# Products of constants into an unused PSUM bank, in TensorE's waits ahead of the second attention

### What does this kernel compute?

```python
x = x + _L0_xattn_ref(_layernorm(x), ctx_1024, ctx_1024, ...)      # 16 heads of 16
x = x + _L0_ffn_ref(_layernorm(x), ...)                            # top 2 of 8 experts, 3 layers each
x = x + _L1_xattn_ref(_layernorm(x), ctx_1024, itok_BxS_0_511, ...) # latent attention, rotated queries
x = x + _L1_ffn_ref(_layernorm(x), ...)                            # top 2 of 8 experts

# end of the first mixture of experts: one summed row v[e] for each expert
v = jnp.einsum('ebso,bse->eo', y, w_tok)
out = jnp.einsum('bse,eo->bso', ind, v)      # ind: which experts a token chose (0 or 1)
```

### What was edited?

A helper `fill` issues float32 products of `trig` with itself (128 rows by 128 columns of weights, 256 or 128 columns moving) into bank 7, columns 0 to 255, which nothing reads before it is written again. The program calls it in seven places: ahead of the wait for v (after the wait for the indicator, now first), after each of the eight pairs of 8-row products, after the last of them, after the transpose of the first tile, after its latent product, and in turn n = 0 ahead of the transposes of the softmax weights.

```diff
             last.then_inc(sB["v_ps"], 1)
+            pe.wait_ge(sB["ind_sb"], 1)
+
+            def fill(count, cols):
+                for _ in range(count):
+                    nc.tensor.matmul(ps[:, 7, 0:cols], trig[:, 0, 0:P], trig[:, 0, P:P + cols], start=True, stop=True)
+
+            fill(2, D)
             pe.wait_ge(sB["v_sb"], 2)
-            pe.wait_ge(sB["ind_sb"], 1)
             for k, m in enumerate(PAIRS):
...
                 last.then_inc(sB["o_ps"], 1)
+                fill(1, P)
+            fill(1, D)
...
             transpose_tile(0, 0)
+            fill(1, D)
             latents(0, 0)
+            fill(2, D)
             pe.wait_ge(sB["x2_ready"], NT // 2)
...
                     project(0)
+                if n == 0:
+                    fill(4, D)
                 if live(i, u):
                     transpose_weights(0)
```

### What does the profiler show before the change?

The page is one execution under the profiler, slowest core; times in us unless marked ns, Lnnn a source line. Parts: engine busy times, 40 slices in busy tenths (PEclk is TensorE's granted clock), DMA queues, the critical chain, the costliest instruction groups (busy, mean ns, idle before and its releaser), DMA issues.

```text
span 658.6 us, 13316 instructions
## 1 busy us (share of the span) xinstructions
PE 613.6 (93%) x4480; PEld 545.9 (83%) x4480; DVE 500.4 (76%) x1302; ACT 298.9 (45%) x1029; POOL 241.1 (37%) x338
## 2 busy tenths in 40 slices
PE   7589999999997999999988899999999988999996
PEld 6489888885986999999778789999999876888885
DVE  4857777773564779977477899899899866888885
ACT  1236565656433765755314534644545532232321
POOL 0521211223354335531024565554555652221211
PEclk9659999999597999999967999999999987999999
DMA  7991000022003111111400000000000000000000
GB/s 235 348 237 18 1 1 1 2 84 62 0 9 104 49 51 49 49 47 28 129 2 0 3 1 1 1 1 1 1 2 2 1 1 0 17 24 25 17 25 25
DMA packets 27464, 27.32 MB, mean 41 GB/s; under 512 B 8163, under 2 KB 25637, under 8 KB 27141
## 3 DMA queue, kind: packets, MB, share of 16 engines
q1 hardware_dynamic: 23413, 19.26, 9.7%
q0 software_dynamic: 1872, 5.11, 2.9%
q10 hardware_dynamic: 2112, 2.10, 1.0%
HBM read 22.27 MB, written 4.19 MB: 40 GB/s over the span
## 4 chain that ended last, share of the span: by engine, by line
PE 61%; DVE 25%; issue 5%; POOL 5%; DMA 3%; ACT 1%; SPq 0%; POOLq 0%; DVEq 0%; ACTq 0%
PE ps L1906 12%; PE ps L1725 11%; PE ps L1547 6%; PE ps L1732 5%; DVE turned L1280 4%; DVE pmax L1299 3%; DVE pc L1295 3%; POOL pc L584 3%; PE ps L1588 3%; PE ps L1505 2%; PE ps L1822 2%; DVE rot L1287 2%; PE ps L1680 2%; PE ps L1537 2%; DVE psm L1303 2%
## 5 line engine op out<-in xcount | busy, mean ns | idle before, releaser
L1725 PE MATMUL ps<-work,b 128*128 128x128 f32 x624 | 75.2, 282 | 0.1
L1725 PEld LDWEIGHTS ps<-work,b 128*128 128x128 f32 x624 | 73.8, 198 | 0.5 <-ACT work L787 0.3
L554 POOL DMA_INDIRECT lg_all<-xn_dram,tok_i x39 | 39.4, 1011 | 67.4 <-PE ps L1713 53.6
L787 ACT ACTIVATE work<-ps,bst 128x128 f32<-128x128 f32 x156 | 48.7, 363 | 27.6 <-PE ps L1725 27.6
L1280 DVE TENSOR_TENSOR turned<-ps,trig 128x512 f32<-128x512 f32 x64 | 42.6, 684 | 9.4 <-PE ps L1822 9.0
L1813 PE MATMUL ps<-vw_hi,pcT_hi 128*128 128x256 f32 (+1 forms) x160 | 47.6, 297 | 0.6 <-DVE pcT_lo L1318 0.6
L855 ACT ACTIVATE pc<-pc,pmax 128x77 f32<-128x77 f32 x128 | 44.1, 347 | 5.4 <-DVE pmax L1299 4.8
L1813 PE MATMUL ps<-vw_hi,pcT_lo 128*128 128x256 f32 (+1 forms) x160 | 45.9, 287 | 0.0
L1813 PE MATMUL ps<-vw_lo,pcT_hi 128*128 128x256 f32 (+1 forms) x160 | 45.7, 285 | 0.0
L1838 PE MATMUL ps<-krbd,rot 64*128 64x154 f32 x512 | 44.4, 315 | 0.6 <-POOL rot L594 0.6
L584 POOL TENSOR_TENSOR pc<-pc,psm 128x616 f32<-128x616 f32 x32 | 39.6, 1237 | 13.9 <-DVE psm L1305 13.9
(11 more groups left out here) (272 smaller groups left out, 1667.9 us busy)
## 6 DMA issues: line engine op xcount, KB each, us to landing
w<-in_L_ffn_w SPq DMA_DIRECT2D x6, 1024.0 KB
x<-in_x ACTq DMA_DIRECT2D x4, 512.0 KB, 10.0
xn_dram<-xng SPq DMA_DIRECT2D x16, 128.0 KB, 1.8
we<-in_L_ffn_We SPq DMA_DIRECT2D x2, 1024.0 KB, 6.6
out<-y SPq DMA_DIRECT2D x16, 128.0 KB, 1.7
trig<-in_c_trig SPq DMA_DIRECT2D x1, 1024.0 KB, 9.9
b<-in_L_xattn_w_out SPq DMA_DIRECT2D x1, 1024.0 KB, 10.8
b<-in_L_ffn_b SPq DMA_DIRECT2D x1, 1024.0 KB, 4.5
```

Source lines behind the costliest of these rows:

```text
L554: pool.indirect_dma_start(out=g0[:, s, :], out_offset=None, in_=io["xn_dram"], in_offset=bass.IndirectOffsetOnAxis(ap=tok_i[:, c:c + 1], a ...
L787: last = nc.scalar.activation((h1, h2)[l][:, s, m], ps[:, 3 * l + s, P * m:P * m + P], ACT.Relu, bias=bst[:, s, l, m:m + 1])
L1725: last = nc.tensor.matmul(ps[:, 3 * l + s, P * m:P * m + P], stage[:, s, l, k, P * m:P * m + P], (hx, h1)[l][:, s, k, :], start=k == 0, st ...
```

### How long did it take before?

| | us |
|---|---|
| median of 3 runs | 654.55 (654.49 to 657.04) |
| the profiled execution, its own time | 660.38 |
| span of the profiled execution | 658.6 |
| TensorE (PE) busy | 613.6 (93%) |
| VectorE (DVE) busy | 500.4 (76%) |
| ScalarE (ACT) busy | 298.9 (45%) |
| GpSimd (POOL) busy | 241.1 (37%) |
| chain that ended last, by engine | PE 61%, DVE 25%, issue 5%, POOL 5% |

### What was predicted before the run?

TensorE and VectorE take turns on the chain, TensorE partly at half clock. +1.0 - 3.3 - 3.0 = -5.3 us, less what the clock's moved phase takes back, about -4.5 us: 650.0 us, range 647.5 to 657.0.

### What happened to the run time?

New time over old: 1.0086, so slower.

The changed kernel is slower: 661.37 us median (22 runs) against 654.16 us (22 runs) of the kernel before. The ratio of the means is 1.0086, 95% interval 1.0068 to 1.0105, with two runs of the changed kernel in a slower state (666.71 and 666.97 us) left out. The medians of all runs are 7.2 us apart, 1.1%.

A forecast was written before the change was run, and what follows sets the result against it.

The forecast's parts named there:

- A product between the pairs: Between the pairs of 8-row products: one added 128-column product was put at 0.23 to 0.30 us, partly running while VectorE adds.
- If the clock holds: Condition on the first turn, 332.80 to 340.47 us: with TensorE's clock held, it shrinks by about 3.3 us.
- the strongest way to the other side: Products between the pairs too thin, clock falls, half speed on the chain: 2 to 4 us, 657 us or more; slower 0.18.
- The first queries: Ahead of the first turn: added products, less 1 us given back, make the first queries start about 1 us late.
- The first turn: From 332.80 to 340.47 us: shrinks by about 3.3 us, not by half, since VectorE's rotations keep their length.
- the fit of the four products into the wait at the turn's end: Four 256-column products of turn 0, 1.8 us, were to fit TensorE's 2.12 us wait at 347.73 us.
- Turn 0: From 347.73 to 356.86 us: shrinks by about 3 us.

### Why was the prediction wrong?

It forecast 650.0 us (range 647.5 to 657.0), faster; the measured median is 661.37 us, and the kernel is 0.86% slower (interval 0.68 to 1.05%). **The cause is the eight 128-column products between the 8-row ones.** They lengthen TensorE's part of the chain ahead of the second attention's first transpose; with just these eight taken out, the kernel took 654.98 us, no different from the 654.49 us of before (ratio 1.002, interval 0.9985 to 1.0055), and with just these eight put into the kernel before (and two waits swapped) it took 665.14 us. In the trace the stretch from the first 8-row product to the first transpose is 4.94 us before, 13.79 us after, and 6.32 us with the eight taken out of the changed kernel: 7.5 us for eight products, 0.93 us each.

Point by point:

- **A product between the pairs was put at 0.23 to 0.30 us: this term failed most.** The period of a pair at full clock went from 0.47 us (four starts 0.118 us apart, the first two lines below) to 1.09 us, so one such product costs 0.62 us; at half the clock it went from 0.85 to 1.87 us, 1.0 us for one. The 0.23 us is right for the product itself: cut to 8 rows, it made the period 0.70 us, that is 0.23 us more. The other 0.39 us is paid for going from 8 rows to 128 and back. The same eight products in one block behind the pairs made the stretch 9.54 us and the time 656.19 us, with the amount of work unchanged. There the eight and one of 256 columns took 4.39 us, most of it at half the clock; less 0.85 us for the latter that is an estimated 0.44 us for each of 128 rows, and one of 8 rows between the pairs took 0.43 us at half. So it is the alternation that costs, not the 128 rows. Timeline of TensorE before:

```profile
325.26 0.28 PE L1771 MATMUL ps<-v_hi,indT 8*128 8x256 f32 x1
...
325.73 0.28 PE L1771 MATMUL ps<-v_hi,indT 8*128 8x256 f32 x1
...
329.85 0.69 PE L1779 MATMUL ps<-ident,xn 128*128 128x128 f32 x2 [0.63 <-DVE xn L1243]
```

  The weight loads show where the change of rows is paid (timeline of TensorE's weight loads, after; L1768 is the added product, L1777 the 8-row ones):

```profile
322.51 0.50 PEld L1768 LDWEIGHTS ps<-trig 128*128 128x128 f32 x2
323.24 0.28 PEld L1777 LDWEIGHTS ps<-v_hi,indT 8*128 8x128 f32 x1 [0.23 <-issue]
323.40 0.33 PEld L1777 LDWEIGHTS ps<-v_lo,indT 8*128 8x128 f32 x1
...
324.39 0.50 PEld L1768 LDWEIGHTS ps<-trig 128*128 128x128 f32 x2 [0.22 <-issue]
```

  The load of the next 8-row weights starts only at 323.24 us, after 0.23 us of idle, and that of the next 128-row weights after 0.22 us, while those between equal products follow one another without a gap. The Trainium skill, page "TensorE: Matmul & The Clock Gate", section "The mechanism", says that a weight load is pulled ahead of products in flight when its row group doesn't conflict with theirs or when it goes into the background buffer. The trace fits this for neighbours of equal rows, whose loads of 0.18 us are hidden in starts 0.12 us apart; at the change of rows, either way, the load was not hidden. What held it back there isn't shown.

- **"If the clock holds" failed too, though the forecast named it as the strongest way to the other side.** The clock fell from 1.00 to 0.50 at about 322.5 us, 2.7 us after the first pair's start, with a 128-row product after every pair; without the eight it fell after 2.4 us. TensorE was busy without a gap all the while. (The Trainium skill, page "TensorE: Matmul & The Clock Gate", section "What's actually happening", has the gate follow how busy the engine has recently been; by the busy time of these rows it would have stayed open, so the measurement decides: the clock fell while the products of 8 rows ran.) From there a pair with its added product took 1.87 us. The rival was priced at 2 to 4 us, which is 0.25 to 0.5 us for each of eight products; the stretch grew by 8.85 us, 7.5 us of it by the eight at 0.93 us. That its 657 us or more came true is in good part luck: the clock fell without the eight too, and there nothing was lost.

- **The first queries were to start about 1 us late; they started 8.85 + 0.34 = 9.2 us late.** VectorE's work between the pairs does not hide the added products, since the first transposes stand behind all eight pairs in TensorE's order: the normalised tile was ready at 325.51 us and waited 8.0 us. Before the change TensorE's only idle time from the first pair to these transposes was the 0.63 us just ahead of them (L1779 above), so no more than that could be hidden.

- **The first turn was to shrink by 3.3 us; it shrank by 2.3 us.** The mechanism was right: the 256-column products brought the clock back at 336 us, ahead of the first query products, and the queries and scores ran at full clock (the turn took 12.64 us against 14.93 us). With only the products between the pairs, the clock stayed at half until 344 us and the turn took 14.45 us. What failed here is the fit of the four products into the wait at the turn's end. Counted as 1.8 us, they took 3.20 us, as the clock fell at about 346.4 us, behind TensorE's wait of 1.74 us ahead of 345.55 us. GpSimd was through with the softmax weights at 348.60 us, and the transposes started at 349.46 us, about 0.8 us late. With the eight in one block behind the pairs the clock stayed at 1.00 from 330 us on, the four took 1.9 us and fitted, and the first turn took 11.83 us, 3.1 us less than before.

- **Turn 0 was to shrink by 3 us; it shrank by 1.2 us.** The 3 us were TensorE's time at half clock, and TensorE's own way from the transposes to the second 16 score products did shrink by about that, from 9.1 to 6.1 us (timeline). But at full clock the turn belongs to VectorE. In the kernel before, turn 0 (partly at half clock) took 14.98 us and the next turn, all at full clock, 377.12 - 362.71 = 14.41 us: there was about 0.6 us to be had, to be read in the trace before the change was made. With the eight in one block behind the pairs, all of turn 0 at full clock and its transposes on time, it took 14.50 us, 0.5 us less than before. The 13.79 us of the changed kernel go with a start about 0.8 us late, which the first turn paid: the two turns together took 26.43 us there and 26.33 us with the block. The end of the next turn in the chain before, then the chain of turn 0 after the change (start, us, what):

```profile
377.12 0.55 PE ps L1803 x3
```

```profile
346.26 3.20 PE ps L1768 x8
349.46 0.54 PE ps L1813 x3
...
355.33 0.72 DVE pc L1295
...
356.87 1.32 DVE st_all L1231 x4
...
361.98 1.23 POOL pc L584
363.25 0.55 PE ps L1813 x3
```

  From 350.7 us to the next transposes at 363.25 us the chain has no product of TensorE. So of the 6.3 us that the two turns were to give back, 3.5 us came.

What the ten 256-column products are worth by themselves isn't settled: the trace with the eight taken out has the way from the first 8-row product to the transposes of turn 1 1.6 us shorter than before, but the times show no difference (ratio 1.002, interval 0.9985 to 1.0055). Whether denser products between the pairs could hold the clock was not tried.

### What carries over to other kernels?

Before work is put "into the waits" of an engine, ask whether it really waits there: between the 8-row products TensorE had next to no idle time, so each added product went onto the chain, behind which the next stage's first transposes stood. Price an added product where it stands, next to products of another number of rows, not by a run of equal ones. And to price a clock that holds, look for the same turn at full clock in the same trace: it shows at once which engine takes over as the limit.

### What did the runs show of the hardware that was not expected?

- Going from products of 8 rows to one of 128 rows and back cost 0.39 us at full clock and 0.59 us at half, beside the product itself (periods of 1.09 against 0.70 us, and 1.87 against 1.28 us).
- The granted clock fell to half behind products of 8 rows while TensorE showed no gap, also with a 128-row product taking 0.42 us of every 1.09 us. It came back behind a few float32 products of 128 rows and 256 columns and the latent products: at about 336.1 us after the change and at about 329.0 us where the eight were taken out, each time just ahead of the first query products.
